# First stage of a four-layer attention and feed-forward kernel: the weight fold is placed ahead of the first keys, and part of its masked evictions goes to ScalarE

**Trace summary.** One profiled execution on the slowest core, in us unless ns is written; L12 is line 12 of the kernel. 1 busy time (PEld: TensorE's weight loads), 2 busy tenths in 40 slices (PEclk: granted clock), 3 DMA queues, 4 the chain that ended last, 5 costly groups with the idle time before them and its releaser, 6 DMA issues. The chain is left out here.

```text
span 2526.8 us, 41893 instructions
## 1 busy us (share of the span) xinstructions
PE 2344.4 (93%) x14341; PEld 1629.8 (65%) x14344; DVE 1776.1 (70%) x2945; ACT 964.8 (38%) x1320; POOL 1470.3 (58%) x854
## 2 busy tenths in 40 slices
PE   5979999999899998899999999997778799999995
PEld 5645555555899986555555578996567555555563
DVE  6866777774399998577777535995888467777726
ACT  2223444443233332344444423332421244444425
POOL 2755888887055554289898913551200078888850
PEclk9987999999799998899999988998789889999997
DMA  7544444441644333253534153441110334444400
GB/s 256 195 137 102 111 103 103 109 98 41 192 122 118 120 106 90 61 123 91 117 96 112 47 175 87 122 115 23 49 76 1 86 83 102 107 106 99 102 26 15
DMA packets 113418, 254.16 MB, mean 101 GB/s; under 512 B 45334, under 2 KB 68358, under 8 KB 111968
## 3 DMA queue, kind: packets, MB, share of 16 engines
q1 hardware_dynamic: 113312, 252.76, 37.7%
HBM read 228.36 MB, written 24.35 MB: 100 GB/s over the span
## 5 line engine op out<-in xcount | busy, mean ns | idle before, releaser
L1077 DVE TENSOR_REDUCE at_mx<-at_pm 112x1 f32<-112x500 f32 x1152 | 722.4, 668 | 301.9 <-PE at_pm L882 300.5
L857 POOL TENSOR_TENSOR at_pp<-at_p 125x896 f32<-125x896 f32 x288 | 631.9, 2195 | 181.5 <-ACT at_p L1053 181.5
L1053 ACT ACTIVATE at_p<-at_sc 125x896 f32<-125x896 f32 x576 | 498.0, 916 | 606.3 <-PE at_sc L916 606.1
L927 PE MATMUL at_cx<-at_p,keys_v 125*64 125x448 f32 x2304 | 495.7, 551 | 0.0
L864 POOL TENSOR_TENSOR at_pp<-at_pp 125x896 f32<-125x896 f32 x192 | 405.8, 2114 | 11.5
L882 PE MATMUL at_pm<-keys_kr,at_qr 64*112 64x500 f32 x1152 | 292.5, 455 | 26.7 <-DVE at_mx L1077 18.4
L882 PEld LDWEIGHTS at_pm<-keys_kr,at_qr 64*112 64x112 f32 x1152 | 141.5, 175 | 225.1 <-DVE at_mx L1077 164.3
L927 PEld LDWEIGHTS at_cx<-at_p,keys_v 125*64 125x64 f32 x2304 | 140.2, 136 | 209.5 <-issue 170.7
L1916 POOL TENSOR_TENSOR ex_al<-ex_a,ex_ah 128x896 fp32r<-128x896 f32 x64 | 137.6, 2149 | 219.7 <-ACT ex_ah L1889 219.7
L907 PE MATMUL at_sc<-at_qh,keys_kh 64*125 64x448 f32 x1152 | 221.8, 371 | 0.0
L909 PE MATMUL at_sc<-at_ql,keys_kh 64*125 64x448 f32 x1152 | 219.2, 368 | 0.0
(11 more groups left out here) (322 smaller groups left out, 3788.9 us busy)
## 6 DMA issues: line engine op xcount, KB each, us to landing
keys_kr<-keys_turned_high SPq DMA_DIRECT2D x96, 375.0 KB, 8.7
keys_kh<-keys_turned_high SPq DMA_DIRECT2D x96, 375.0 KB, 5.1
keys_kl<-keys_turned_low SPq DMA_DIRECT2D x96, 375.0 KB, 7.2
keys_v<-keys_roped SPq DMA_DIRECT2D x48, 375.0 KB
ex_cx<-choice SPq DMA_DIRECT2D x32, 336.0 KB, 4.9
ex_cx<-choice SPq DMA_DIRECT2D x32, 224.0 KB, 4.3
ex_cx<-choice SPq DMA_DIRECT2D x16, 448.0 KB, 4.4
w_f<-in_Wg SPq DMA_DIRECT2D x32, 192.0 KB, 2.9
```

Source lines behind the costliest of these rows:

```text
L857: nc.gpsimd.tensor_tensor(pp[:, slot, :, :], p[:, 2 * i % SLOTS, :, :], p[:, (2 * i + 1) % SLOTS, :, :], ALU.add).then_inc(paired.sem, 1)
L927: last = nc.tensor.matmul(cx[64 * z:64 * z + 64, 0, 0:W], v[:, u, c, :], p[:, c % SLOTS, z, :], start=c == 0, stop=c == KC - 1)
L1053: nc.scalar.activation(p[:, c % SLOTS, :, :], sc[0:KP, c % 2, :, 0:W], ACT.Exp).then_inc(exped.sem, 1)
L1077: nc.vector.tensor_reduce(mx3[:, u, at:at + 1], pm[0:PW, m % 2, 0:MW], AX.X, ALU.max).then_inc(maxread.sem, 1)
```

**Old kernel.**

| what | value |
|---|---|
| median of 3 runs | 2528.18 us (2522.55 to 2529.55) |
| profiled execution | 2528.53 us |
| its span | 2526.8 us |
| mean granted TensorE clock | 0.941 |
| TensorE busy, whole span | 93% |
| VectorE busy, whole span | 70% |
| first stage | about 0 to 177 us of the span |

**Computes.**

```python
# x (16, 56, 256), ctx_512 (16, 1500, 64); 4 layers of cross attention + feed-forward
# layer 0, attention, what its first stage prepares:
xn = layernorm(x)
q  = xn @ Wq.T                 # per head h: 128 values, H = 16
q  = q @ w_kc_q[h]             # 128 -> 192, then rope over the 56 positions
q  = rope(q) @ W_qr[h]         # 192 -> 64
q  = q @ W_kr[h].T             # 64 -> 64, so that scores are q . rope(ctx)
keys = rope(ctx_512)           # 1500 keys of width 64 for each of 16 batches
out  = softmax(q @ keys.T) @ keys  @ w_kc_kv[h] @ Wo[:, h]
```

**Patch.** The loads of x, the identity and the weights of heads 0 to 7 are issued first, then the keys of step 0 and the two tables, then the other heads. TensorE folds heads 0 to 7 before it transposes x, then heads 8 to 15 and F; the keys of step 0 are turned after F, ahead of slot 0. VectorE normalizes x first, takes the low parts of heads 0 to 7, then the cosine product of step 0, the low parts of x, those of heads 8 to 15, and the additions of step 0. The F evictions are split: ScalarE does folds 0, 2 and 4 with four scaled copies each, VectorE does 1, 3 and 5. The low parts of the turned keys of step 0 come after the cosine product of step 1. ScalarE copies out the roped keys of step 0 (keep_values(0)) last, so their store, and with it the load of step 2's keys, comes after the fold.

```diff
--- before.py
+++ after.py
@@ -327,6 +327,7 @@
     XB = (NT + 1) // 2
     FB = QT // 2
     BT0 = 3
+    FIRST = 8
     with ExitStack() as ctx:
         sb, ps = arrays_of(nc, ctx, "fq")
         kc = sb("kc", [KP, 2, KC, 2, DC])
@@ -412,16 +413,17 @@
                     sp.wait_ge(tlow.sem, tlow.at(TH * (k + 1)))
                     sp.dma_start(hdram[:, k, :], th[:, k % 2, :].bitcast(F32)).then_inc(stored_t[k % 2].sem, 16)
                     sp.dma_start(ldram[:, k, :], tl[:, k % 2, :].bitcast(F32)).then_inc(stored_t[k % 2].sem, 16)
-                load_keys(0)
-                for name, a in (("cos_n", cos), ("sin_n", sin)):
-                    for rows in SPLIT:
-                        sp.dma_start(a[rows, :], ins[name][rows, :]).then_inc(tabled.sem, 16)
                 sp.dma_start(K.x[:, :, :], ins["x"].rearrange("(t p) d -> p t d", p=128)).then_inc(xloaded.sem, 16)
                 sp.dma_start(K.ident[:, :], ins["ident"]).then_inc(identified.sem, 16)
                 for g in range(H // HG):
                     part = slice(g * HG, (g + 1) * HG)
                     sp.dma_start(wq[:, part, :], ins["wq0"].rearrange("p (h o) -> p h o", h=H)[:, part, :]).then_inc(hloaded[g].sem, 16)
                     sp.dma_start(kcq[:, part, :], ins["kcq0"].rearrange("p (h n) -> p h n", h=H)[:, part, :]).then_inc(hloaded[g].sem, 16)
+                    if g == 1:
+                        load_keys(0)
+                        for name, a in (("cos_n", cos), ("sin_n", sin)):
+                            for rows in SPLIT:
+                                sp.dma_start(a[rows, :], ins[name][rows, :]).then_inc(tabled.sem, 16)
                 sp.dma_start(wqr.rearrange("p z k m -> p (z k m)"), ins["wqr0"]).then_inc(floaded.sem, 16)
                 sp.dma_start(wkr.rearrange("p h d -> p (h d)"), ins["wkr0"]).then_inc(floaded.sem, 16)
                 sp.dma_start(own, ins["own_q"]).then_inc(floaded.sem, 16)
@@ -447,7 +449,7 @@
                     if r == 0:
                         pe.wait_ge(roped.sem, roped.at(2 * (k + 1)))
                     if t == BT0 + 8:
-                        pe.wait_ge(unfolded.sem, unfolded.at(H + FB + 4))
+                        pe.wait_ge(unfolded.sem, unfolded.at(H + FB // 2 + 4))
                     elif BT0 + 4 <= t < BT0 + 8:
                         pe.wait_ge(tlow.sem, tlow.at(t))
                     elif t >= 2:
@@ -461,7 +463,7 @@
                         pe.wait_ge(bloaded.sem, bloaded.at(48))
                         pe.wait_ge(tlow.sem, tlow.at(BT0 + 3))
                     else:
-                        pe.wait_ge(unfolded.sem, unfolded.at(H + FB + g))
+                        pe.wait_ge(unfolded.sem, unfolded.at(H + FB // 2 + g))
                     for h in range(4 * g, 4 * g + 4):
                         at = (h // 2 % 2) * D
                         last = nc.tensor.matmul(pt[64 * (h % 2):64 * (h % 2) + 64, (BT0 + 4) % 2, at:at + D], kckv[:, h, :], wo[:, h, :],
@@ -507,26 +509,32 @@
                         whole(s, 1)
                         shared(s - 1)
 
+                def fold(h):
+                    if h % HG == 0:
+                        pe.wait_ge(hloaded[h // HG].sem, hloaded[h // HG].at(32))
+                    if FIRST <= h < FIRST + XB:
+                        pe.wait_ge(xlow.sem, xlow.at(h - FIRST + 1))
+                    elif h >= 6:
+                        pe.wait_ge(unfolded.sem, unfolded.at(h - 5))
+                    for c in range(2):
+                        last = nc.tensor.matmul(bank[:, c_bank(h), c * 192:(c + 1) * 192], wq[:, h, c::2], kcq[:, h, :], start=True, stop=True)
+                    last.then_inc(folded.sem, 1)
+
+                for h in range(FIRST):
+                    fold(h)
                 pe.wait_ge(identified.sem, identified.at(16))
-                for r in range(TH):
-                    turn(0, r)
                 for t in range(NT):
                     pe.wait_ge(norm.normed.sem, norm.normed.at(t + 1))
+                    if t % 2 == 0:
+
+                        pe.wait_ge(unfolded.sem, unfolded.at(t // 2 + 3))
                     for c in range(2):
                         to, _ = turned_x(t // 2)
                         last = nc.tensor.transpose(to[:, c, t % 2 * 128:(t % 2 + 1) * 128], K.xn[:, t, c::2], K.ident[:, :])
                     if t % 2 or t == NT - 1:
                         last.then_inc(xturned.sem, 1)
-                for h in range(H):
-                    if h % HG == 0:
-                        pe.wait_ge(hloaded[h // HG].sem, hloaded[h // HG].at(32))
-                    if 2 <= h < 6:
-                        pe.wait_ge(xlow.sem, xlow.at(h - 1))
-                    if h >= 6:
-                        pe.wait_ge(unfolded.sem, unfolded.at(h - 5))
-                    for c in range(2):
-                        last = nc.tensor.matmul(bank[:, c_bank(h), c * 192:(c + 1) * 192], wq[:, h, c::2], kcq[:, h, :], start=True, stop=True)
-                    last.then_inc(folded.sem, 1)
+                for h in range(FIRST, H):
+                    fold(h)
                 pe.wait_ge(floaded.sem, floaded.at(48))
                 for k in range(FB):
                     pe.wait_ge(unfolded.sem, unfolded.at(H - 6 + k + 1))
@@ -538,7 +546,10 @@
                             last = nc.tensor.matmul(bank[:, f_bank(k), at:at + 128], wqr[half, z, i // 2, :],
                                                     wkr[half, i + i // 3:i + i // 3 + 2, :].rearrange("p h d -> p (h d)"), start=True, stop=True)
                     last.then_inc(folded.sem, 1)
-                pe.wait_ge(unfolded.sem, unfolded.at(H + FB))
+                for r in range(TH):
+                    turn(0, r)
+                pe.wait_ge(unfolded.sem, unfolded.at(H + FB // 2))
+                pe.wait_ge(chigh.sem, chigh.at(H + FB // 2))
                 for s in range(SLOTS):
                     large(s)
                     k, r = step_of(s)
@@ -586,23 +597,25 @@
                         nc.vector.tensor_tensor(by_batch(prod[:, s % 2, t, :]), by_batch(bank[:, s % 2 * 2 + z, 0:HN]),
                                                 tab[:, s % 3, t, None, :].to_broadcast([128, NB, S]), ALU.mult).then_inc(bigs.sem, 1)
 
+                def fold_low_part(h):
+                    dve.wait_ge(chigh.sem, chigh.at(h + 1))
+                    nc.vector.tensor_tensor(of_head(K.Cl, h), by_side(bank[:, c_bank(h), 0:384]), of_head(K.Ch, h).bitcast(F32),
+                                            ALU.subtract).then_inc(unfolded.sem, 1)
+
+                dve.wait_ge(xloaded.sem, xloaded.at(16))
+                norm.vector(dve)
+                for h in range(FIRST):
+                    fold_low_part(h)
                 dve.wait_ge(tabled.sem, tabled.at(64))
                 cosine(0)
-                dve.wait_ge(xloaded.sem, xloaded.at(16))
-                norm.vector(dve)
-                add(0)
-                for r in range(TH):
-                    low(0, r)
                 for b in range(XB):
                     dve.wait_ge(xhigh.sem, xhigh.at(b + 1))
                     have, to = turned_x(b)
                     nc.vector.tensor_tensor(K.xl[:, :, to], have, K.xh[:, :, to].bitcast(F32), ALU.subtract).then_inc(xlow.sem, 1)
-                for h in range(H):
-                    dve.wait_ge(chigh.sem, chigh.at(h + 1))
-                    nc.vector.tensor_tensor(of_head(K.Cl, h), by_side(bank[:, c_bank(h), 0:384]), of_head(K.Ch, h).bitcast(F32),
-                                            ALU.subtract).then_inc(unfolded.sem, 1)
-                dve.wait_ge(floaded.sem, floaded.at(48))
-                for k in range(FB):
+                for h in range(FIRST, H):
+                    fold_low_part(h)
+                add(0)
+                for k in range(1, FB, 2):
 
                     i, _ = f_tiles(k)
                     at = (0, 2, 1)[i % 3]
@@ -610,6 +623,8 @@
                     nc.vector.tensor_tensor(K.F[:, i:i + 3:2, :, :], bank[:, f_bank(k), :].rearrange("p (i z m) -> p i z m", i=2, z=2),
                                             own[:, at:at + 2, None, :].to_broadcast([128, 2, 2, 128]), ALU.mult).then_inc(unfolded.sem, 1)
                 cosine(1)
+                for r in range(TH):
+                    low(0, r)
                 add(1)
                 dve.wait_ge(qtabled.sem, qtabled.at(16))
                 for s in range(SLOTS):
@@ -671,17 +686,35 @@
                     for y in range(2):
                         nc.scalar.copy(qT[:, 2 * a + y, n * HN:(n + 1) * HN], bank[:, 4 + y, 0:HN]).then_inc(kept.sem, 1)
 
+                def fold_high_part(h):
+                    act.wait_ge(folded.sem, folded.at(h + 1))
+                    nc.scalar.copy(of_head(K.Ch, h), by_side(bank[:, c_bank(h), 0:384])).then_inc(chigh.sem, 1)
+
                 norm.scalar(act)
-                keep_values(0)
-                for r in range(TH):
-                    high(0, r)
+                for h in range(FIRST):
```

(24 more changed lines are left out.)

**Predicted.** VectorE was taken to pace the first 53 us: 10 us or more gained, 6 left at step 2, some 4 at step 3, about 1 given back; stated total 5.5 us, 2528.2 - 5.5 = 2522.7 us, range 2517 to 2527.5.

**After the run.** About level: a run takes 0.33% less time than it did.

The changed kernel took 2517.59 us in the median of 16 runs (2510.72 to 2523.95), the kernel before 2524.14 us in 16 runs beside them. The ratio is 0.9967, 95% interval 0.9959 to 0.9976, so it is faster by 0.33%, which is 8.3 us, or 6.1 to 10.3 us by the interval. The profiled execution took 2516.21 us.

The account below looks back on a forecast made before the run.

Parts of the forecast that it names:

- the head start: First 53 us, paced by VectorE: slot 0 begins near 34 or 35 us, step 1's additions end 10 us or more earlier.
- a change within 0.3% as the likeliest case: Whole kernel: time within 0.3% of before, chance 0.69, against 0.27 for faster and 0.04 for slower by over 0.3%.
- x lands near 6 us: Kernel start: x alone is needed first and lands near 6 us, 3.3 us before VectorE's old start at 9.26 us.
- Half of the 3.68 us of masked evictions leaves VectorE, 1.8 us: Before the slot loop: three of six F evictions leave VectorE, half of 3.68 us, so 1.8 us.
- The waits that are filled: Before the slot loop: low parts of step 0's keys fill VectorE's 3.54 us hole; its turned-key waits go, some 3 us more.
- The load of step 2's keys comes late and gives part back: Step 0's keys are stored only near 37 us; step 2's cosine product starts near 46 us against 52.28, 6 us left.
- The output weights queue ahead of the store of step 1's keys, and step 3's keys land near 63 to 65 us, so only 4 us are left: Slot loop: 4.1 MB of turned stores and output weights take 13.5 us; step 3's cosine product stood at 68.17 us before.
- TensorE and the small gaps give back about 1 us, and later steps keep their shift: Slot loop: TensorE, ahead by then, and small gaps in VectorE's loop give back about 1 us; later steps stay shifted.
- 5.5 us in all: Whole kernel: total gain forecast, 2528.2 - 5.5 = 2522.7 us.
- The stage's end passes the lead on whole: End of the first stage: its shift is passed on to the rest of the program, 5.5 us in all.

**Why the prediction was right on the head start and wrong on what the slot loop makes of it.**

The forecast was 2522.7 us, a gain of 5.5 us, with a change within 0.3% as the likeliest case. Measured was 2517.59 us, a ratio of 0.9967 (0.9959 to 0.9976), or 8.3 us with an interval of 6.1 to 10.3; the same kernel on another occasion gave 0.9972 (0.9958 to 0.9986), 7.1 us. So it was faster by about 0.3%, and the case that I called likeliest was not the one measured. The gains are what to compare: the forecast of the time started from 2528.2 us, the median of three runs, where sixteen gave 2524.14 us.

**The main cause** is that VectorE, which paces the first stage up to its slot loop, begins sooner, because x is loaded first: its first statistics start at 6.11 us, where its first operation before was at 9.26 us. With the load order alone put back (keys and tables ahead of x, all else changed), the first statistics start at 11.78 us and the kernel takes 2525.65 us, ratio 0.9997 (0.9981 to 1.0013): no measurable gain is left. In the trace the slot loop then ends at 165.11 us (start of its last rope), against 166.53 before and 161.69 and 160.19 in two traces of the changed kernel. So the load order carries 3.4 to 4.9 us of a lead of 4.8 to 6.3 us. The other 1.4 us belong to the rest of the rearrangement, which earned them although VectorE began 2.5 us later in that run than before the change.

Point by point:

- *x lands near 6 us.* Right: 6.11 us, and 5.88 us in the second trace of the changed kernel, taken on the other occasion. The forecast gave this as an estimate without a row behind it.
- *Half of the 3.68 us of masked evictions leaves VectorE, 1.8 us.* Right in size: 1.97 us of them are left on VectorE. With all six back on VectorE, the loop's last rope starts at 162.00 us, 0.3 to 1.8 us later than in the two traces of the changed kernel. The time, ratio 0.9987 (0.9975 to 0.9999), points to 4 or 5 us; its interval overlaps with both of the changed kernel's, so whether this part is worth more than the trace shows stays open.
- *The waits that are filled.* Right: the wait for GpSimd's sine product ahead of the additions of step 1 fell from 3.54 to 0.53 us. The prediction had these additions end at 38 to 40 us; they end at 38.2 us, 11.5 us earlier than before.
- *The load of step 2's keys comes late and gives part back.* Right: the cosine product of step 2 starts at 46.72 us (forecast 46) after an idle time of 5.82 us.
- *The output weights queue ahead of the store of step 1's keys, and step 3's keys land near 63 to 65 us, so only 4 us are left.* The landing was about right (66.23 us in one trace, 64.78 in another), and what was left was 1.94 and 3.39 us. While VectorE waits for these keys, the loop's end does follow them: from step 3's cosine product to the last rope it took 95.4 us in both traces of the changed kernel, and 95.4 us again with the old load order and with all masked evictions on VectorE. But the wait is not 5 us to be had. With the output weights loaded early, step 3's cosine product started at 61.89 us (4.3 us sooner than in the first trace, 2.9 us sooner than in the second), VectorE then waited 2.20 us for TensorE, and the last rope started at 161.16 us, 0.5 us sooner than in the one and 1.0 us later than in the other. The kernel took 2517.12 us, ratio 0.9969. TensorE had itself paused for 3.31 us, up to 49.60 us, when VectorE was late by step 2's keys, and ran at a granted clock of 0.50, its lower level of 1.2 GHz, from 58 to 64 us.
- *TensorE and the small gaps give back about 1 us, and later steps keep their shift.* The first half is the step that failed. Taken as a loss, it has the wrong sign, and taken as a gain it is too small: from step 3's cosine product to the loop's end the lead grew by 2.9 us in the first trace (1.94 to 4.84 us) and by 2.9 us in the second (3.39 to 6.34 us). Of this, 1.33 us are a wait of VectorE for TensorE, which the kernel before has ahead of its rope at 82.70 us and the changed one doesn't have there. Another 0.6 us came from GpSimd being idle beside VectorE: step 3's cosine product took 1.76 us after the wait, against 2.33 before. The second half held: the lead was 4.87 us at step 4's cosine product and 4.84 us at the last rope.
- *5.5 us in all.* This is not the sum of the terms. Four us left and 1 us lost make 3 us, or 5 us if the 1 us is a gain. That 5.5 us lies inside the 4.8 to 6.3 us of the traces is luck.
- *The stage's end passes the lead on whole.* Right, as far as the times can tell: the changed kernel held back by two memsets in front reached its last rope 4.1 us later than the changed kernel beside it, and was 3.7 us slower by the medians, 4.0 us by the ratios (0.9988 against 0.9972, intervals that still touch).

The size: a lead of 4.8 to 6.3 us at the loop's end, around the forecast 5.5, and a measured gain of 7 to 8 us whose intervals begin at 3.5 and 6.1 us. The top of the lead lies in both intervals, its lower end in one. The profiled pair differs by 12.4 us, and 7.4 of the 7.6 us beyond the lead lie where the granted clock differs: 1.65 us in the first stage's last matmuls, 1.71 us in attention, 4.01 us in routing. They are not the change's. Attention took 449.2 us before and 447.5 and 450.1 us in the two traces of the changed kernel. The first stage's end, from the last rope on, took 9.5 us in these two, but 11.1 us in the held-back kernel and in the one with early output weights, as it did before the change. Routing was long in the kernel before and in the changed kernel's second trace (35.15 and 35.27 us at a granted clock of 0.61), and short in the changed kernel's first trace and in the held-back one (31.14 and 31.31 us at 0.73). The Trainium skill says in "TensorE: Matmul & The Clock Gate", section "What's actually happening", that the number of matmuls that run at the slower clock at a kernel's start varies from run to run of the same kernel. The two traces of one program here differ in the same way in the middle of the kernel, 31.14 against 35.27 us of routing. Whether the change also shifts the odds of such steps over many executions stays open: the ratios leave room for 1 to 3 us, and no run separates them.

**What to carry to other kernels.**

Load first what the pacing engine needs first, and check by putting only the load order back: here the gain was no longer measurable without that order, though 1.4 us of lead were still there in the trace. Such a run can overstate the order's worth, when the code behind it was rearranged to match it and now waits. Before counting a visible wait as loss, ask whether another engine is late at the same place: a wait of 5 us was removed, and the loop ended 0.5 us earlier than in one trace of the same kernel and 1.0 us later than in another. Add up the terms of a forecast once more before relying on its total. Do not read a gain off one pair of profiles when it is a few microseconds; compare landmarks up to the last instruction that the change touches, and the granted clock of the stretches after it.

**What the runs showed of the hardware that I had not expected.**

- One program, two traces: the fold of heads 8 to 15 ran at a granted clock of 1.00 in one (32 matmuls in 5.45 us) and of 0.69 in the other (7.12 us). In both, TensorE had been nearly idle for about 2 us before (2.52 and 1.85 us of waiting for VectorE).
- A store's own place in the queue decides when the next load can start. From the store of keys to the next load's issue took 4.24 us with the queue free (36.52 to 40.76 us), and 13.01 us behind 4.1 MB of stores and weights (46.36 to 59.37 us). With the weights moved ahead it took 9.74 us behind the 1.5 MB of stores. The Trainium skill, "DMA: Bandwidth & Descriptors", section "Queues, rings and completion order", says that each DMA engine consumes descriptors in ring order; the trace agrees, as the 13.01 us show.
- VectorE slows down beside GpSimd: the same 125x1536 product took 1.76 us with GpSimd idle and 2.33 to 2.40 us when GpSimd worked beside it in the slot loop, and the two additions 1.83 us with GpSimd idle ahead of the loop and 3.7 us beside it in the loop.
